# Pairwise bilinear products: four output stores per tile instead of seven

## The edit

Each tile's output goes out in four chunks instead of seven. Counted in fields i, the chunks were (0, 2), (2, 4), (4, 6), (6, 8), (8, 10), (10, 14), (14, 23), of 45, 41, 37, 33, 29, 46 and 45 pairs; they are (0, 4), (4, 8), (8, 12), (12, 23), of 86, 70, 54 and 66 pairs. On the first tile alone the first two chunks are stored in two halves each, and the counts that the semaphores are waited for take these two more stores in. A store still has 128 rows, one per partition, now of 13,824 to 22,016 bytes instead of 7,424 to 11,776.

```diff
--- before.py
+++ after.py
@@ -91,9 +91,19 @@
     assert TILES % X_BUFFERS == 0
 
 
-    CHUNKS = [(0, 2), (2, 4), (4, 6), (6, 8), (8, 10), (10, 14), (14, F - 1)]
+    CHUNKS = [(0, 4), (4, 8), (8, 12), (12, F - 1)]
+
+    FIRST_PARTS = [[(0, 2), (2, 4)], [(4, 6), (6, 8)], [(8, 12)], [(12, F - 1)]]
     chunk_first = [min(n for n, p in enumerate(products) if p[0] >= i0) for i0, _ in CHUNKS]
-    chunk_end = chunk_first[1:] + [PRODUCTS]
+
+
+    def end_of(i1):
+
+        return sum(p[0] < i1 for p in products)
+
+    def stores_of(n):
+
+        return len(FIRST_PARTS[n]) - 1
     W_PARTS = [(0, 1), (1, 2), (2, 4), (4, 6), (6, 9), (9, COUPLES)]
     X0_PARTS = [(2 * a, 2 * b) for a, b in GROUPS]
 
@@ -176,14 +186,15 @@
 
             def store(c, s, first, left):
                 tile = number(c, s)
-                for n, (i0, i1) in enumerate(CHUNKS):
-                    sp.wait_ge(scaled, tile * PRODUCTS + chunk_end[n])
-                    cols = out_cols(i0, i1)
-                    sp.dma_start(out_tiles[tile, :, cols], out_sb[:, cols]).then_inc(stored[n], 16)
+                for n, chunk in enumerate(CHUNKS):
+                    for i0, i1 in FIRST_PARTS[n] if first else [chunk]:
+                        sp.wait_ge(scaled, tile * PRODUCTS + end_of(i1))
+                        cols = out_cols(i0, i1)
+                        sp.dma_start(out_tiles[tile, :, cols], out_sb[:, cols]).then_inc(stored[n], 16)
 
             all_tiles(sp, store)
             for n in range(len(CHUNKS)):
-                sp.wait_ge(stored[n], 16 * TILES)
+                sp.wait_ge(stored[n], 16 * (TILES + stores_of(n)))
 
         @block.scalar
         def _(act):
@@ -299,7 +310,8 @@
                     for m, (slot, _) in zip(steps[n], taken):
                         i, j0, jn = products[m]
                         if m in chunk_first and not first:
-                            dve.wait_ge(stored[chunk_first.index(m)], 16 * tile)
+                            n_chunk = chunk_first.index(m)
+                            dve.wait_ge(stored[n_chunk], 16 * (tile + stores_of(n_chunk)))
                         if m == 0:
                             if first:
                                 for part in range(len(X0_PARTS)):
```

## What the kernel has to compute

```python
B, F, E = (4096, 24, 64)
i_idx, j_idx = pairs of itertools.combinations(range(F), 2)
xi = x[:, i_idx, :]
xj = x[:, j_idx, :]
return jnp.einsum('bpe,pef->bpf', xi, W) * xj        # (4096, 276, 64)
```

## The kernel as it stood

| what | value |
|---|---|
| time, median of 3 runs (lowest to highest) | 776.88 us (776.79 to 778.16) |
| the profiled execution: its time, its span | 781.54 us, 778.5 us |
| TensorE matmul busy | 730.3 us (94% of the span) |
| VectorE busy | 666.5 us (86%) |
| ScalarE busy | 52.4 us (7%) |
| DMA: moved, mean rate | 319.46 MB, 410 GB/s |
| written to HBM, read from HBM | 289.41 MB, 29.88 MB |
| mean granted TensorE clock | 0.991 |

### Its profile

The page is one execution under the profiler, slowest core; times in us unless marked ns, Lnnn a source line. Parts: engine busy times, 40 slices in busy tenths (PEclk is TensorE's granted clock), DMA queues, the critical chain, the costliest instruction groups (busy, mean ns, idle before and its releaser), DMA issues.

```text
span 778.5 us, 11271 instructions
## 1 busy us (share of the span) xinstructions
PE 730.3 (94%) x3648; PEld 450.9 (58%) x3648; DVE 666.5 (86%) x960; ACT 52.4 (7%) x65; POOL 0.7 (0%) x6
## 2 busy tenths in 40 slices
PE   6999999999999999999999999999999999999991
PEld 4666666666565555565555655555555556556560
DVE  3999999998989888889889898888988988988991
ACT  1000000000000000000000000000000000000000
POOL 0000000000000000000000000000000000000000
PEclk9999999999999999999999999999999999999996
DMA  9999999999999999999999999999999999999995
GB/s 365 411 425 427 427 426 422 421 424 426 420 418 418 419 430 418 421 422 420 420 426 419 417 415 408 416 417 405 403 406 406 423 405 404 403 412 419 411 406 213
DMA packets 37883, 319.46 MB, mean 410 GB/s; under 512 B 4208, under 2 KB 4208, under 8 KB 13168
## 3 DMA queue, kind: packets, MB, share of 16 engines
q1 hardware_dynamic: 33696, 296.50, 91.7%
q10 hardware_dynamic: 4176, 22.81, 7.2%
HBM read 29.88 MB, written 289.41 MB: 410 GB/s over the span
## 4 chain that ended last, share of the span: by engine, by line
DMA 58%; PE 23%; DVE 12%; issue 5%; DVEq 0%; SPq 0%; ACT 0%
DMA out_dram<-out_sb 57%; PE slot L243 21%; DVE out_sb L313 12%; PE slot L227 2%; DMA x_sb<-x_dram 1%; DVEq L309 0%; SPq L182 0%; ACT xt_sb L196 0%; DVEq L107 0%
## 5 line engine op out<-in xcount | busy, mean ns | idle before, releaser
L313 DVE TENSOR_TENSOR out_sb<-slot,x_sb 128x640 f32<-128x640 f32 (+8 forms) x960 | 666.5, 763 | 96.3 <-PE slot L243 65.7
L243 PE MATMUL slot<-w_sb,xt_sb 64*128 64x320 f32 (+7 forms) x3264 | 681.9, 484 | 25.9 <-DVE out_sb L313 21.2
L243 PEld LDWEIGHTS slot<-w_sb,xt_sb 64*128 64x128 f32 x3264 | 409.6, 186 | 267.4 <-DVE out_sb L313 190.9
L196 ACT COPY xt_sb<-slot 128x768 f32<-128x768 f32 x64 | 51.2, 799 | 684.9 <-PE slot L227 656.8
L227 PEld LDWEIGHTS slot<-identity,x_sb 128*128 128x128 f32 x384 | 41.3, 142 | 44.0 <-DVE out_sb L313 23.3
L227 PE MATMUL slot<-identity,x_sb 128*128 128x128 f32 x384 | 56.6, 284 | 6.2 <-DMA x_sb<-x_dram 6.2
L196 ACT ACT_TABLE_LOAD x1 | 1.3, 1283 | 1.2 <-PEq L332 1.2
L218 POOL TENSOR_SCALAR_AFFINE_SELECT identity<-identity 128x128 f32<-128x128 f32 x1 | 0.3, 294 | 0.2 <-POOL identity L216 0.2
L216 POOL MEMSET identity<- 128x128 f32 x1 | 0.2, 206 | 0.3 <-POOLq L332 0.3
L332 POOL MEMSET const-bfloat16-1.0<- 128x1 bf16 x1 | 0.1, 102 | 0.0
L332 POOL MEMSET const-uint8-127<- 128x1 uint8 x1 | 0.1, 102 | 0.0
## 6 DMA issues: line engine op xcount, KB each, us to landing
out_dram<-out_sb SPq DMA_DIRECT2D x64, 1440.0 KB, 19.1
out_dram<-out_sb SPq DMA_DIRECT2D x32, 1472.0 KB, 20.1
out_dram<-out_sb SPq DMA_DIRECT2D x32, 1312.0 KB, 19.3
out_dram<-out_sb SPq DMA_DIRECT2D x32, 1184.0 KB, 20.2
out_dram<-out_sb SPq DMA_DIRECT2D x32, 1056.0 KB, 21.0
out_dram<-out_sb SPq DMA_DIRECT2D x32, 928.0 KB, 20.6
x_sb<-x_dram ACTq DMA_DIRECT2D x29, 768.0 KB, 10.6
x_sb<-x_dram SPq DMA_DIRECT2D x2, 768.0 KB, 15.4
```

Of the source, the lines that this page charges most:

```text
L196: nc.scalar.copy(xt_sb[s % 2][:, k0:k1].rearrange("p k b -> p (k b)"), slots[slot][:, 0:(k1 - k0) * P]).then_inc(xt_ready, 1)
L243: return nc.tensor.matmul(slots[slot][:, at * E:(at + jn) * E], xt_sb[s % 2][rows, i // 2, :], w_sb[rows, col * E:(col + jn) * E], start=T ...
L313: nc.vector.tensor_tensor(out_sb[:, o:o + jn * E], slots[slot][:, at:at + jn * E], x_tile[:, xj:xj + jn * E], ALU.mult).then_inc(scaled, 1)
```

## A guess before measuring

The prediction took the DMA engines to bound most of the run, at 23.1 to 24.0 us a tile. Fewer packets would save 9.8 us, counted as 8.5 us for computing's floor in early tiles: 768.5 us, between 761 and 776.

## Timing with the edit

Run time went down by 0.63%.

| | median of 6 runs (lowest to highest) |
|---|---|
| before | 776.84 us (776.67 to 778.53) |
| after | 772.39 us (772.32 to 772.68) |
| ratio after to before | 0.9937, 95% interval 0.9925 to 0.995 |

The change makes the kernel 4.45 us faster, 0.6%. The profiled execution after took 772.68 us, with a span of 770.9 us. The one before took 781.54 us, 4.7 us over its median, so the difference of the two spans (7.6 us) is larger than that of the kernels.

A forecast was written before the change was run, and what follows sets the result against it.

The forecast's parts named there:

- The main cause: Output stores: 94 of 224 go, 12,032 rows fewer and no bytes, taking the DMA-paced tile to 22.8 to 23.7 us.
- the cost of a packet: On the DMA queues: about 13 ns a packet beyond 0.037 ns a byte, saving 0.31 us a tile.
- the forecast's sum of 9.8 us: Over the whole run: 12,032 rows fewer save 156 us of engine time, 9.8 us on 16 engines.
- DMA engines set the pace: For most of the run, a tile's output and x take 23.1 to 24.0 us at DMA share 1.00 to 1.01.
- early tiles meet the floor of computing: In early tiles, TensorE and VectorE cannot go below 22.86 us a tile, so 8.5 us of saving was counted.
- The forecast's way to a slower kernel: VectorE's first chunk is issued 3.4 us later; 0.3 us a tile left waiting gives about 785 us; slower had chance 0.12.

## Review

### Why the prediction was right, and which of its terms was not

The forecast was 768.5 us, in a range of 761 to 776 us; the measured time is 772.39 us against 776.84 us. The direction and its cause were right, the gain was 4.45 us where 8.4 us were forecast, and it is the width of the range that took this in.

**The main cause was right.** Storing a tile in four pieces instead of seven takes 24 row packets and 3 small ones a tile from each DMA engine, and DMA sets the pace. Storing each of the four pieces as two stores issued together, with every wait as coarse as in the new kernel, took the time to 781.2 us (cuts at even pairs) and 780.2 us (at odd pairs); storing three pieces took it to 771.4 us. In the middle of the run one tile follows another by 23.58, 23.63, 23.77 and 23.81 us with 3, 4, 7 and 8 stores: about 0.047 us a store. Cuts at odd and even pairs give the same 23.81 us, so the place at which rows start is not the cause. Three stores fewer, over the 30 tiles from the third on, give 3 x 0.047 x 30 = 4.2 us of the 4.45 us measured.

**The term that was mis-sized is the cost of a packet.** The forecast drew a line through the mean time of a row in two queues, one of loads with rows of 6,144 bytes and one mostly of stores with rows of 9,899 bytes on average, and read 13 ns a packet beyond its bytes, 0.31 us a tile for three stores. Measured, a store costs 47 ns for eight rows and one small packet on an engine, about 5 ns each, and three stores 0.14 us a tile. The means held more than bytes and a fixed cost: rows of 11,776 bytes took 466 ns on average and 441 ns in the median, and most of the difference comes from 462 of the 4,096 rows, which took 60 to 440 ns longer; what held these up is not shown. At the end of the run, where one engine works alone, eight rows of 11,520 bytes follow each other in 428 ns each and rows of 16,896 bytes in 626 ns: 0.037 ns a byte and 3 to 5 ns a row. With the 9 ns of the small packet that is 33 to 49 ns a store, which agrees with the 47 ns from the tile times. In the old kernel the medians of rows of 6,144 and 11,520 bytes, 234 and 432 ns, give about 8 ns a row: the forecast's sum of 9.8 us would have been 6 us with these, and some 4 us with 5 ns.

The Trainium skill, DMA: Bandwidth & Descriptors, section Why small descriptors are slow (HBM only), tells of about 3 cycles a packet on an engine's internal bus, and the page's section Where 436 GB/s comes from puts the fabric at 850 MHz; if the bus runs at that clock, 3 cycles are 3.5 ns, an estimate from that page. The 3 to 5 ns a row of this trace agree with it, on rows far larger than the page has in mind.

**"DMA engines set the pace" was too coarse: in the new kernel one of them does.** In its late stretch fifteen engines finish the first store of a tile within 0.16 us of each other, 8 us after its issue, and the sixteenth 8.9 us later; both kernels end with one engine busy (DMA share 0.05 to 0.06), for 4.2 us after and 6.5 us before. That engine runs some 3 to 4% below the others: eight rows of 22,016 bytes take it 6.82 us, where the median row of all engines, 822 ns, gives 6.58 us. In every profile each store was issued at least 3 us before the last engine had finished the stores ahead of it. So there is always work for that engine, and a saving of its time shows in full.

**That early tiles meet the floor of computing was wrong as a reason to count less.** TensorE and VectorE do pass the second to the sixth tile at 22.6 to 22.9 us each in both kernels, and the late chain of waits holds computing alone. But the slowest engine falls behind by about 1 us a tile in the meantime and works this off later, so what it is spared in those tiles counts too. In the new kernel the last VectorE instruction ends at 757.9 us, and the last store lands at 770.4 us.

**The forecast's way to a slower kernel, that a chunk of 86 pairs makes VectorE wait, was seen in part and does not show in the time.** The wait for landings did grow, from 27.5 to 42.7 us in all, and the median time to landing fell only from 19.6 to 17.6 us, where by the forecast's estimate the first chunk needs 3.4 us more to be written. But the wait does not go with the time: storing three pieces, of up to 99 pairs, VectorE waited 5.5 us and the kernel took 771.4 us, and with four pieces in two stores each (even cuts) it waited 40.8 us and the kernel took 781.2 us.

**What stays open.** In both profiles of the old kernel the tiles of the last third are 0.3 us longer than those of the middle (24.1 against 23.8 us), in the kernels with eight stores 0.3 to 0.6 us, and in those with three or four not at all. In the old kernel the rise adds 2.6 and 2.0 us to the two profiled executions, which took 781.54 and 778.86 us against a median of 776.84 us; with eight stores, cut at even pairs, it adds 5.8 us up to the last four tiles, more than the 3 us by which that kernel passed the 778 us estimated from 0.047 us a store. How much of it an ordinary run of the old kernel holds, and so whether part of the measured 4.45 us belongs to it, is not shown. The old kernel's traces do show where it sits: in the late tiles, while x rows are being loaded, three rows of 9,472 bytes on what their times mark as the slow engine take about 530 to 700, 479 and 430 to 500 ns, where they took 355 to 390 ns earlier. What stalls them was not tried. With eight stores the rise looks different: it begins at the tile (the nineteenth with even cuts, the twenty-fifth with odd ones) at which the last engine's lag behind the next has shrunk to about 1 us or less, so there no single engine holds the run back.

### What to carry to other kernels

Where DMA sets the pace, price a store by its packets on one engine: here about 47 ns for eight rows and a semaphore write, with rows of 6.7 to 25 KB. Fewer and longer stores gained down to three a tile; a point at which a chunk's own wait leaves the slowest engine without work was not reached here. Read the cost of a packet from medians of several sizes, or from one engine's undisturbed rows, not from a queue's total: in the profiled executions the packets' recorded time fell by 9.8 us an engine, their span by 7.6 us, and the median time of the kernel by 4.45 us. Look at the last microseconds of the DMA share: 1/16 there is a sign that one engine has fallen behind the fifteen others. Then see whether it always has work; if so, a longer wait for landings on the computing side need not be a loss.

### What the runs showed of the hardware

- One of sixteen DMA engines was slower by 3 to 4%, although all had the same rows: in the new kernel the lag of the sixteenth behind the fifteenth grew from 0.2 us in the first store to 9 to 11 us in the last third. The Trainium skill, DMA: Bandwidth & Descriptors, section Latency and other measured facts, tells of two engines that are usually slower in traces and guesses at a cause on GpSimd's DMA path; here no DMA is issued from GpSimd, and one engine is slower all the same. The trace does not say which one it is.
- The slow engine stops being slow when the computing engines stop. In the new kernel VectorE's last instruction ends at 757.9 us; the slow engine's row of 17,920 bytes that starts at 757.5 us still takes 681 ns, the next ones 667 ns each, the median of all engines, though the fifteen others go on storing until 766.2 us (DMA share 0.94 from 760 to 766 us). In the two profiles of the old kernel its rows likewise fall to the common time (356 ns for 9,472 bytes) within 0.3 us of VectorE's end at 762.8 and 761.4 us, with the others at work until 771.6 and 769.9 us. What ties the two is not shown.
- Rows that start or end at odd multiples of 256 bytes cost no more than those at even ones: 23.81 us a tile with either, and 780.2 against 781.2 us.
- Consecutive rows on an engine overlap by 3 to 4 ns in the record (a row of 441 ns, the next start after 437 to 438 ns), so a sum of packet durations overstates an engine's time by just under 1%, and a DMA share of 1.01 is read in that light.
